# Values multiplied in six groups a unit (3, 3, 3, 3, 2, 2 tiles) in place of eight groups of two, in a decoder layer on eight cores

## The chip, the cores and the metric

The kernel runs on the eight cores of one Trainium2 chip. Its time is that of the slowest core, in microseconds. The cores share nothing: each computes 512 of the 4096 rows of the output. Below, PE is TensorE, DVE VectorE, ACT ScalarE, POOL GpSimd and SP SyncE, the engine that issues most DMAs.

## The reference

A pre-norm decoder layer on x of shape (2, 2048, 512), with 16 heads of 32. What matters here is the self-attention:

```python
Q = apply_rope(proj(W_q), pos, inv_freq)
K = apply_rope(proj(W_k), pos, inv_freq)
V = proj(W_v)
scores = jnp.einsum('bhqd,bhkd->bhqk', Q, K) / jnp.sqrt(jnp.float32(DK))
attn = jax.nn.softmax(scores, axis=-1)
out = jnp.einsum('bhqk,bhkd->bhqd', attn, V)
out = out.transpose(0, 2, 1, 3).reshape(b, s, D)
return out @ W_o.T
```

It is added to x. A cross-attention over 77 context rows with a GELU, and a linear layer with weights of +1 and -1, scale, bias and clip follow, each behind a layer norm and each added to x.

## The kernel before

A core owns 512 queries and all 2048 keys of its batch. After the projections (up to about 125 us), the attention runs in `attend`. Its work is cut into eight **units** (`UNITS`): a unit is one half of the queries (256) with one chunk of four heads. A unit has 16 **steps** (`KT`), one for each tile of 128 keys, so there are 128 steps (`NSTEP`); step s belongs to unit s // 16 and is its tile k = s % 16.

What a step does:
- **Scores** (`scores(s, half)`, L1226): keys by queries for two heads at a time, two float16 products of 256 columns into one of three PSUM banks (`SC_BANKS`). A step has two such halves. Half number n waits on the semaphore `ex` until the exponential of half n - 3 has been taken, since it writes into the same bank.
- **Exponentials** (ACT, L1328): one of 128x512 for each half, from the bank into one of six slots of `pr` (`NP`). The first of a step waits until the values of the step six before have been multiplied (`pv`) and its add is done (`ps_p`).
- **Values** (`values(s)`, L1250): for each of the four heads a float32 product of a 128x32 piece of `v_all` with the exponentials, to 32 rows of the PSUM bank `OV`. The four stand side by side in columns of the array. In the profile every float32 product counts as two instructions, so a tile is 8 of them.
- **Sums of the rows**: POOL adds up the exponentials of nine tiles of a unit (`pool_tiles`: 0, 1, 3, 4, 6, 7, 9, 10, 12) in `psum_p` (L1480); the others get four products with a matrix of ones on PE (L1235, `row_sums`), and so does `psum_p` at the end. In the last unit DVE adds six tiles too (`dve_tiles`).
- **Bursts for the maxima** (`Maxima.burst`, L336): the row maxima of later units are estimated from four row-tiled products of 512 columns into four banks (`RING`). DVE reduces all four in one instruction (`Maxima.reduce`, L346), and the next burst waits for it (`ring.freed`). The bursts of the attention stand at steps `later_at(j)` = 2, 4, 6, 8, 11, 13, 15, 17, 20, ..., 107, between the two halves of scores of their step.

All engines run lists written out in this code; no scheduler decides. PE's list is: half 0 of the scores, what `STEP_USES[s]` holds (a burst, or work of the tail), half 1, and then in some steps a group of values. `VALUES_LAG` = 2 says that a tile is multiplied two steps after its scores at the earliest, `VALUES_AT_ONCE` = 2 that a group has two tiles: at every odd step s the tiles of steps s - 3 and s - 2. Tiles 14 and 15 of a unit so fall at step 1 of the next one. ACT copies the unit's sums out of `OV` (`evacuate`, L1309) ahead of the exponentials of step `EVACUATE_AT` = 2 of the next unit; the first values of the next unit wait for that (`od_ok`). DVE inverts the sums in four parts (L1382), POOL multiplies (L1463), ACT and POOL split the result into two float16 parts (L1314, L1458).

In steps 109 and 110 PE also runs twelve products each of the output projection of the first half of the queries (L946), and up to step 125 more of the tail.

Of the kernel before, what the change touches and what calls it, by code (L numbers as in the profile page):

```python
# [41 lines left out]
KT = S // P  # L42
# [22 lines left out]
def pool_tiles(u):  # L65

    return (0, 1, 3, 4, 6, 7, 9, 10, 12) if u < NU - 1 else (0, 1, 3, 5, 7, 9, 11, 13)


def dve_tiles(u):  # L70

    return () if u < NU - 1 else (2, 4, 6, 8, 10, 12)
# [8 lines left out]
def adds_before(tiles, u):  # L81
    return sum(max(0, len(tiles(i)) - 1) for i in range(u))
# [35 lines left out]
SPARE = (NSTEP - 6) % NP  # L118
IDLE_PRODUCTS = 10
VALUES_LAG = 2  # L120
VALUES_AT_ONCE = 2
EVACUATE_AT = VALUES_LAG + VALUES_AT_ONCE - 2


NTAB = 3
# [8 lines left out]
def after(eng, sem, count):  # L134

    if count > 0:
        eng.wait_ge(sem, count)
# [7 lines left out]
def unit(u):  # L145
    return UNITS[u]
# [1003 lines left out]
def attend(block, sb, sem, proj, evac, ps, ident, v_all, mxs, stacks, ring, late, out):  # L1150


    with ExitStack() as st:
# [25 lines left out]
        @block.sync  # L1179
        def _(sp):  # L1180
            for ok in stacks.ones_ok:
                sp.wait_ge(ok, 1)
            sp.wait_ge(proj, 2 * len(JOBS) + KT)
            sp.wait_ge(late.signed, 1)
            sp.wait_ge(late.w_lo, 1)
            sp.dma_start(ks[1][MR:MR + 1, :, :], ks[0][MR:MR + 1, :, :]).then_inc(ks1_ones, 16)
            events = [(0, "high", CH - 1), (0, "late", 0), (NSTEP, "out", 0)]
            events += [(max(0, KT * (first_unit(i) - 1)) + 0.25, "keys", i) for i in range(1, len(CHUNK_OF_LOAD))]
            events += [(USE_AT["mm", u, 0, 0][1] + 0.5, "row", u) for u in range(1, NU)]
            for _, kind, u in sorted(events):  # L1190
                if kind == "late":
                    late.load(sp)
                elif kind == "high":
                    stacks.load_high_keys(sp, u)
                elif kind == "keys":
                    if u >= 2:

                        sp.wait_ge(sc, 2 * KT * first_unit(u - 1))
                    stacks.load_keys(sp, u)
                elif kind == "row":  # L1200
                    mxs.store(sp, qs, u)
                else:
                    tl.store(sp, 0)
            tl.store(sp, 1)
            sp.wait_ge(tl.o_out, 16 * NT * HALVES)

        @block.tensor
        def _(pe):
            def scores(s, half):
                u, k = s // KT, s % KT  # L1210
                f, c = unit(u)
                if half == 0 and s == 0:
                    for ok in stacks.ones_ok:
                        pe.wait_ge(ok, 1)
                    pe.wait_ge(stacks.qs_in, stacks.QUERY_LOADS)
                if half == 0 and s == KT * first_unit(1):
                    pe.wait_ge(ks1_ones, 16)
                if half == 0 and k == 0:
                    pe.wait_ge(mxs.m_in[u % 2], mxs.ROW * (u // 2 + 1))
                    stacks.wait_keys(pe, u)  # L1220
                after(pe, ex, 2 * s + half - len(SC_BANKS) + 1)
                if 2 * s + half < len(SC_BANKS):
                    pe.wait_ge(evac, KT - len(T_BANKS) + 2 * s + half + 1)
                for i in range(2):
                    h = 2 * half + i
                    ins = pe.matmul(ps[:, sc_bank(s, half), i * QH:(i + 1) * QH], ks[load_of(u) % 2][:, h, k * P:(k + 1) * P],  # L1226
                                    qs[:, f, c * HC + h, :], start=True, stop=True)
                ins.then_inc(sc, 1)

            def heads(sums):  # L1230
                return [sums[:, h * QH:(h + 1) * QH] for h in range(HC)]

            def row_sums(p, bank, col, start):
                for h in range(HC):
                    ins = pe.matmul(ps[h * DK:(h + 1) * DK, bank, col:col + QH], ones[:, :], p[h],  # L1235
                                    start=start, stop=start, skip_group_check=True, tile_position=(0, h * DK))
                return ins

            def values(s):
                u, k = s // KT, s % KT  # L1240
                c = unit(u)[1]
                p = [pr[:, s % NP, h // 2, (h % 2) * QH:(h % 2 + 1) * QH] for h in range(HC)]
                if s == 0:
                    pe.wait_ge(evac, KT)
                if k == 0:
                    after(pe, od_ok, u)
                pe.wait_ge(ex, 2 * s + 2)
                for h in range(HC):
                    d0 = (c * HC + h) * DK
                    ins = pe.matmul(ps[h * DK:(h + 1) * DK, OV, 0:QH], v_all[:, k, d0:d0 + DK], p[h],  # L1250
                                    start=(k == 0), stop=(k == KT - 1), skip_group_check=True, tile_position=(0, h * DK))
                if k not in pool_tiles(u) + dve_tiles(u):
                    ins = row_sums(p, OV, QH, False)
                if k == KT - 1 and dve_tiles(u):
                    pe.wait_ge(ps_d, adds_before(dve_tiles, u + 1))
                    ins = row_sums(heads(psum_d[:, :]), OV, QH, False)
                if k == KT - 1:
                    pe.wait_ge(ps_p, adds_before(pool_tiles, u + 1))
                    ins = row_sums(heads(psum_p[:, u % 2, :]), OV, QH, False)
                ins.then_inc(pv, 1)  # L1260

            def do(use):
                if use.kind == "mm":
                    mxs.burst(pe, use)
                elif use.kind == "wo":
                    tl.attention_out(pe, 0, use.t, range(CH), use)
                elif use.kind == "ff":
                    tl.feed_forward(pe, 1, use.t, use)
                else:
                    {"xt": tl.turn, "ctx": tl.context_scores, "co": tl.context_out}[use.kind](pe, use)  # L1270
# [8 lines left out]
            for s in range(NSTEP):  # L1279
                scores(s, 0)  # L1280
                for use in STEP_USES[s]:
                    do(use)
                for t in range(NT):
                    if s == EARLY_OUT[t]:
                        tl.attention_out(pe, 1, t, range(CH - 2))
                scores(s, 1)
                if s >= VALUES_LAG and s % VALUES_AT_ONCE == VALUES_AT_ONCE - 1:
                    for i in range(max(0, s - VALUES_LAG - VALUES_AT_ONCE + 1), s - VALUES_LAG + 1):
                        values(i)
            values(NSTEP - 2)  # L1290
            values(NSTEP - 1)
            for use in STEP_USES[NSTEP]:
# [12 lines left out]
        def _(act):  # L1305
            def evacuate(u):
                act.wait_ge(pv, KT * (u + 1))
                after(act, on_ok, u - 1)
                act.activation(od[:, u % 2, :], ps[:, OV, :], ACT.Copy).then_inc(od_ok, 1)  # L1309

            def high(u):
                for n, c, _, q in parts(u):
                    act.wait_ge(on_ok, n + 1)
                    act.activation(aP[:, 0, c, q], aT[:, c, q], ACT.Copy).then_inc(a_hi, 1)  # L1314

            for s in range(NSTEP):
                u, k = s // KT, s % KT
                if u >= 1 and k == EVACUATE_AT:
                    evacuate(u - 1)
# [39 lines left out]
        def _(dve):  # L1359
# [24 lines left out]
            def multiply_last(part):  # L1384
                _, c, here, q = part
                n = len(invert_at(NU - 1))
                dve.wait_ge(rc_ok, n * (NU - 1) + here.stop * n // QH)
                dve.tensor_tensor(aT[:, c, q], ps[:, OV, here], rc[:, here], ALU.mult).then_inc(on_ok, 1)
# [166 lines left out]
```

## Time and profile before

| | |
|---|---|
| three timed runs | 365.31, 385.68, 402.33 us; median 385.68 |
| the profiled execution | 361.62 us, its span 359.8 us on the slowest core (7) |
| spans of the eight cores | 352.3 to 359.8 us |
| PE busy | 327.1 us (91%) |
| DVE busy | 262.6 us (73%) |
| POOL busy | 248.2 us (69%) |
| ACT busy | 203.7 us (57%) |
| mean granted clock of PE, by core | 0.975 to 0.994 |

A share of busy time is an average over stages. The chain of work that ended last runs over PE for 69% of the span, over DVE for 9%, over POOL for 8% and over ACT for 4%. A matmul's time in the profile includes its way through the array, so two that follow each other overlap; the distance from start to start tells what one costs.

### The profile page before, as it was taken

Reading aid. Unit: us, or ns where it says so; the run is one execution under the profiler, and the core shown is the slowest. Engines: PE = TensorE matmul, PEld = TensorE weight load, DVE = VectorE, ACT = ScalarE, POOL = GpSimd, SP = SyncE. Lnnn points to the kernel's source line nnn. Section 1 sums busy time; section 2 is a strip of 40 time slices with the busy share of each in tenths; the row PEclk is TensorE's granted clock in tenths of the full one; section 3 lists DMA queues with packets and bytes.
Section 4 is the critical chain, followed back from the end, with each engine's and each line's share of the span. In section 5 each row is a group of like instructions: output and inputs, shape, how many; then the busy total and the mean of one; then the engine's idle time right before and its main releaser. Section 6 shows DMA issues by size and latency. Waiting matters only on the chain.

```text
span 359.8 us, 7442 instructions; the slowest of 8 cores (352.3 to 359.8 us)
## 1 busy us (share of the span) xinstructions
PE 327.1 (91%) x2960; PEld 157.2 (44%) x2960; DVE 262.6 (73%) x270; ACT 203.7 (57%) x371; POOL 248.2 (69%) x160
## 2 busy tenths in 40 slices
PE   4688999999999989999998999999999999897683
PEld 1434555443333334444443444444444445544341
DVE  4868797757778787778776577876977942793885
ACT  1433775233124277687876667677777738865320
POOL 7117889899304079679799598798896975995231
PEclk9898999999999999999999899999999999998997
DMA  7998174626995029700801600706208000000002
GB/s 141 264 333 287 64 223 130 198 93 164 226 213 131 2 64 236 148 2 2 179 0 40 138 2 17 159 3 134 44 2 177 2 1 4 2 0 2 0 29 89
DMA packets 18570, 35.50 MB, mean 99 GB/s; under 512 B 2187, under 2 KB 11675, under 8 KB 17640
## 3 DMA queue, kind: packets, MB, share of 16 engines
q1 hardware_dynamic: 18536, 35.02, 38.7%
q8 instruction: 24, 0.39, 0.5%
q14 instruction: 10, 0.08, 0.1%
HBM read 28.69 MB, written 6.29 MB: 97 GB/s over the span
## 4 chain that ended last, share of the span: by engine, by line
PE 69%; DVE 9%; POOL 8%; DMA 4%; ACT 4%; issue 3%; SPq 2%; DVEq 0%; POOLq 0%; ACTq 0%
PE ps L1226 13%; PE ps L1250 12%; PE ps L653 12%; PE ps L682 11%; PE ps L1235 7%; POOL psum_p L1480 6%; PE ps L336 6%; DVE rmax L346 6%; DMA v_all<-in_wq 4%; ACT pr L1328 3%; PE ps L946 2%; PE ps L617 1%; SPq L450 1%; PE ps L989 1%; PE ps L958 1%
## 5 line engine op out<-in xcount | busy, mean ns | idle before, releaser
L346 DVE TENSOR_REDUCE rmax<-ps 128x4 f32<-128x2048 f32 x64 | 146.8, 2293 | 49.6 <-PE ps L336 49.6
L1328 ACT ACTIVATE pr<-ps 128x512 f32<-128x512 f32 x256 | 136.7, 602 | 41.4 <-PE ps L1226 40.9
L1480 POOL TENSOR_TENSOR psum_p<-psum_p,pr 128x1024 f32<-128x1024 f32 x55 | 132.7, 2413 | 18.8 <-ACT pr L1328 13.4
L1226 PE MATMUL ps<-qs,ks 97*128 97x256 f16 x512 | 79.2, 275 | 5.2 <-ACT pr L1328 4.5
L1250 PE MATMUL ps<-pr,v_all 128*32 128x256 f32 x1024 | 73.1, 388 | 2.1 <-ACT pr L1328 2.1
L1226 PEld LDWEIGHTS ps<-qs,ks 97*128 97x128 f16 x512 | 39.1, 97 | 51.2 <-ACT pr L1328 32.4
L682 PE MATMUL ps<-wvT,xT 128*128 128x512 f16 x192 | 44.4, 380 | 0.0
L653 PE MATMUL ps<-xT,wkT 128*128 128x512 f16 x192 | 43.1, 379 | 0.9 <-DVE xT L538 0.9
L1250 PEld LDWEIGHTS ps<-pr,v_all 128*32 128x32 f32 x1024 | 26.9, 109 | 27.1 <-issue 10.1
L1480 POOL TENSOR_TENSOR psum_p<-pr 128x1024 f32<-128x1024 f32 x8 | 18.9, 2363 | 22.3 <-ACT pr L1328 22.3
L1235 PE MATMUL ps<-pr,ones 128*32 128x256 f32 x408 | 32.3, 389 | 0.0
L336 PE MATMUL ps<-km,qm 32*128 32x512 f16 x256 | 25.3, 383 | 5.4 <-DVE rmax L346 4.4
L653 PEld LDWEIGHTS ps<-xT,wkT 128*128 128x128 f16 x192 | 18.6, 98 | 21.7 <-DVE wkT L514 1.2
L682 PEld LDWEIGHTS ps<-wvT,xT 128*128 128x128 f16 x192 | 17.5, 98 | 22.7 <-issue 3.9
L731 ACT ACTIVATE v_all<-ps 128x512 f32<-128x512 f32 x16 | 9.5, 595 | 30.1 <-PE ps L682 30.1
L806 POOL TENSOR_TENSOR pair<-by_cos,pair 128x1024 f16<-128x1024 f32 x10 | 21.3, 2137 | 0.0
L801 POOL TENSOR_TENSOR by_cos<-by_cos,by_sin 128x512 f32<-128x512 f32 x10 | 13.4, 1343 | 10.6 <-DVE by_sin L552 10.6
L726 ACT ACTIVATE pair<-by_cos 128x1024 f16<-128x1024 f32 x10 | 10.5, 1053 | 14.0 <-POOL by_cos L802 7.9
L1382 DVE RECIPROCAL rc<-od 128x64 f32<-128x64 f32 x28 | 15.1, 538 | 4.6 <-ACT od L1309 4.6
L336 PEld LDWEIGHTS ps<-km,qm 32*128 32x128 f16 x256 | 7.4, 90 | 23.7 <-issue 23.7
L1235 PEld LDWEIGHTS ps<-pr,ones 128*32 128x32 f32 x408 | 13.6, 112 | 9.1 <-issue 0.6
L719 ACT ACTIVATE xT<-ps 128x512 f16<-128x512 f32 x16 | 9.3, 596 | 13.9 <-PE ps L617 13.7
(116 smaller groups left out, 318.3 us busy)
## 6 DMA issues: line engine op xcount, KB each, us to landing
ks<-k_scr SPq DMA_DIRECT2D x21, 512.0 KB, 8.8
k_scr<-pair SPq DMA_DIRECT2D x32, 128.0 KB, 2.3
xin<-in_x SPq DMA_DIRECT2D x2, 1024.0 KB, 15.7
qs<-q_scr SPq DMA_DIRECT2D x6, 256.0 KB, 9.5
km<-k_scr SPq DMA_DIRECT2D x3, 512.0 KB, 14.5
xin<-in_x SPq DMA_DIRECT2D x2, 512.0 KB, 5.8
v_all<-in_wk SPq DMA_DIRECT2D x2, 512.0 KB, 10.8
tab<-in_cos SPq DMA_DIRECT2D x4, 256.0 KB, 15.3
```

The costliest lines, as they stand in the source:

```text
L336: ins = pe.matmul(self.ring.ps[:, RING[0] + h, :], self.stacks.qm[rows, c, f * QH + use.qt * P:f * QH + (use.qt + 1) * P], self.stacks.km[ ...
L346: dve.tensor_reduce(self.rmax[:, use.u % 2, :, use.qt, use.kb], self.ring.ps[:, RING[0]:RING[0] + HC, :], AX_X, ALU.max).then_inc(self.rin ...
L653: ins = pe.matmul(ps[:, into, :], wT[m][:, r, c, col:col + P], xT[:, k, n, c, :], start=(c == 0 and i == 0), stop=(c == CH - 1 and i == 2))
L682: ins = pe.matmul(ps[:, into, :], xT[:, r, n, c, t * P:(t + 1) * P], wT[2][:, k, c, :], start=(c == 0 and j == 0), stop=(c == CH - 1 and j ...
L801: pool.tensor_tensor(by_cos[:, q % 3, 0, :], by_cos[:, q % 3, 0, :], by_sin[:, q % 2, 1, :], ALU.subtract).then_inc(re_ok, 1)
L806: pool.tensor_tensor(pair[:, q % 2, 1, :, :], by_cos[:, q % 3, :, :], pair[:, q % 2, 0, :, :], ALU.subtract).then_inc(plo, 1)
L1226: ins = pe.matmul(ps[:, sc_bank(s, half), i * QH:(i + 1) * QH], ks[load_of(u) % 2][:, h, k * P:(k + 1) * P], qs[:, f, c * HC + h, :], star ...
L1235: ins = pe.matmul(ps[h * DK:(h + 1) * DK, bank, col:col + QH], ones[:, :], p[h], start=start, stop=start, skip_group_check=True, tile_posi ...
L1250: ins = pe.matmul(ps[h * DK:(h + 1) * DK, OV, 0:QH], v_all[:, k, d0:d0 + DK], p[h], start=(k == 0), stop=(k == KT - 1), skip_group_check=T ...
L1328: act.activation(pr[:, s % NP, half, :], ps[:, sc_bank(s, half), :], ACT.Exp, scale=SM_SCALE).then_inc(ex, 1)
L1382: dve.reciprocal(rc[:, q0:q0 + w], sums).then_inc(rc_ok, 1)
L1480: pool.tensor_tensor(acc, first, pr[:, s % NP, :, :].rearrange("p a n -> p (a n)"), ALU.add).then_inc(ps_p, 1)
```

## The change

```diff
-VALUES_AT_ONCE = 2
-EVACUATE_AT = VALUES_LAG + VALUES_AT_ONCE - 2
+VALUE_GROUPS = ((0, 1, 2), (3, 4, 5), (6, 7, 8), (9, 10, 11), (12, 13), (14, 15))
+EVACUATE_AT = VALUES_LAG
...
                 scores(s, 1)
-                if s >= VALUES_LAG and s % VALUES_AT_ONCE == VALUES_AT_ONCE - 1:
-                    for i in range(max(0, s - VALUES_LAG - VALUES_AT_ONCE + 1), s - VALUES_LAG + 1):
-                        values(i)
+                if s >= VALUES_LAG:
+                    last = s - VALUES_LAG
+                    for group in VALUE_GROUPS:
+                        if group[-1] == last % KT:
+                            for k in group:
+                                values(last - last % KT + k)
```

A group is multiplied two steps after the scores of its last tile. In a unit the groups stood behind steps 3, 5, 7, 9, 11, 13, 15 and 17 (step 1 of the next unit), and stand now behind steps 4, 7, 10, 13, 15 and 17. `EVACUATE_AT` is 2 as before. The lists of ACT, DVE, POOL and SP hold the same instructions in the same order.

PE at the start of the attention, steps 2 to 6 (the first row is scores of steps 0 to 2; a score half is 2 matmuls, a burst 4, a tile of values 4 here). Before:

```order
L1226 MATMUL ps<-qs,ks 128x256 x10
L336 MATMUL ps<-km,qm 128x512 x4
L1226 MATMUL ps<-qs,ks 128x256 x6
L1250 MATMUL ps<-pr,v_all 32x256 x8
L1226 MATMUL ps<-qs,ks 128x256 x2
L336 MATMUL ps<-km,qm 128x512 x4
L1226 MATMUL ps<-qs,ks 128x256 x6
L1250 MATMUL ps<-pr,v_all 32x256 x4
L1235 MATMUL ps<-pr,ones 32x256 x4
L1250 MATMUL ps<-pr,v_all 32x256 x4
```

Now:

```order
L1226 MATMUL ps<-qs,ks 128x256 x10
L336 MATMUL ps<-km,qm 128x512 x4
L1226 MATMUL ps<-qs,ks 128x256 x8
L336 MATMUL ps<-km,qm 128x512 x4
L1226 MATMUL ps<-qs,ks 128x256 x2
L1250 MATMUL ps<-pr,v_all 32x256 x12
L1235 MATMUL ps<-pr,ones 32x256 x4
L1226 MATMUL ps<-qs,ks 128x256 x6
```

The group between the bursts of steps 2 and 4 is gone, and the first group stands behind the second burst with three tiles.

PE in the fifth unit, from behind the last row sums of the fourth (steps 66 to 74). Before:

```order
L1235 MATMUL ps<-psum_p,ones 32x256 x4
L1226 MATMUL ps<-qs,ks 128x256 x6
L336 MATMUL ps<-km,qm 128x512 x4
L1226 MATMUL ps<-qs,ks 128x256 x2
L1250 MATMUL ps<-pr,v_all 32x256 x8
L1226 MATMUL ps<-qs,ks 128x256 x6
L336 MATMUL ps<-km,qm 128x512 x4
L1226 MATMUL ps<-qs,ks 128x256 x2
L1250 MATMUL ps<-pr,v_all 32x256 x4
L1235 MATMUL ps<-pr,ones 32x256 x4
L1250 MATMUL ps<-pr,v_all 32x256 x4
L1226 MATMUL ps<-qs,ks 128x256 x6
```

Now:

```order
L1235 MATMUL ps<-psum_p,ones 32x256 x4
L1226 MATMUL ps<-qs,ks 128x256 x6
L336 MATMUL ps<-km,qm 128x512 x4
L1226 MATMUL ps<-qs,ks 128x256 x6
L1250 MATMUL ps<-pr,v_all 32x256 x12
L1235 MATMUL ps<-pr,ones 32x256 x4
L1226 MATMUL ps<-qs,ks 128x256 x2
L336 MATMUL ps<-km,qm 128x512 x4
L1226 MATMUL ps<-qs,ks 128x256 x8
L336 MATMUL ps<-km,qm 128x512 x4
L1226 MATMUL ps<-qs,ks 128x256 x2
L1250 MATMUL ps<-pr,v_all 32x256 x12
```

The bursts of steps 69 and 71 had a group between them and have four score halves alone now; a group of three tiles stands on either side.

## Rows read from the trace of the kernel before

**Rows 1.** Page, costly groups: line, operands, count, busy, mean, idle before
```profile
L346 DVE TENSOR_REDUCE rmax<-ps 128x4 f32<-128x2048 f32 x64 | 146.8, 2293 | 49.6 <-PE ps L336 49.6
L1226 PE MATMUL ps<-qs,ks 97*128 97x256 f16 x512 | 79.2, 275 | 5.2 <-ACT pr L1328 4.5
L336 PE MATMUL ps<-km,qm 32*128 32x512 f16 x256 | 25.3, 383 | 5.4 <-DVE rmax L346 4.4
```
**Rows 2.** Timeline of PE, steps 8 to 11: start, duration, line, [idle before]
```profile
136.91 0.40 PE L336 MATMUL ps<-km,qm 32*128 32x512 f16 x4
137.24 0.83 PE L1226 MATMUL ps<-qs,ks 97*128 97x256 f16 x6
137.99 1.07 PE L1250 MATMUL ps<-pr,v_all 128*32 128x256 f32 x16
139.00 0.83 PE L1226 MATMUL ps<-qs,ks 97*128 97x256 f16 x6
139.86 0.40 PE L336 MATMUL ps<-km,qm 32*128 32x512 f16 x4
140.19 0.39 PE L1226 MATMUL ps<-qs,ks 97*128 97x256 f16 x2
140.51 0.64 PE L1250 MATMUL ps<-pr,v_all 128*32 128x256 f32 x8
```
**Rows 3.** Timeline of PE and ACT, steps 71 to 73
```profile
234.20 1.07 PE L1250 MATMUL ps<-pr,v_all 128*32 128x256 f32 x16
235.08 0.61 PE L1235 MATMUL ps<-pr,ones 128*32 128x256 f32 x8
235.63 0.83 PE L1226 MATMUL ps<-qs,ks 97*128 97x256 f16 x6
236.06 1.57 ACT L1328 ACTIVATE pr<-ps 128x512 f32<-128x512 f32 x3 [0.89 <-PE ps L1226]
...
236.71 0.39 PE L1226 MATMUL ps<-qs,ks 97*128 97x256 f16 x2 [0.25 <-ACT pr L1328]
```
**Rows 4.** Timeline of DVE: the reduction between the bursts of rows 2
```profile
137.42 2.29 DVE L346 TENSOR_REDUCE rmax<-ps 128x4 f32<-128x2048 f32 x1 [0.66 <-PE ps L336]
```
**Rows 5.** Timelines of PE and ACT: start and end of the fifth unit
```profile
226.87 0.83 PE L1226 MATMUL ps<-qs,ks 97*128 97x256 f16 x6
227.64 0.40 PE L336 MATMUL ps<-km,qm 32*128 32x512 f16 x4
...
250.64 0.83 PE L1226 MATMUL ps<-qs,ks 97*128 97x256 f16 x6
...
227.01 0.60 ACT L1309 ACTIVATE od<-ps 128x512 f32<-128x512 f32 x1 [1.35 <-PE ps L1235]
227.50 2.06 ACT L1328 ACTIVATE pr<-ps 128x512 f32<-128x512 f32 x4
```
**Rows 6.** Timeline of ACT in the third unit; chain of waits in the last
```profile
196.38 0.42 ACT L1314 ACTIVATE aP<-aT 128x256 f16<-128x256 f32 x1 [2.07 <-POOL aT L1463]
...
313.00 3.35 POOL psum_p L1480
...
319.80 2.37 POOL psum_p L1480
```
**Rows 7.** PE in core 7, its clock (third from the right), then PE and clock in core 2
```profile
197.34 0.88 PE L1226 MATMUL ps<-qs,ks 97*128 97x256 f16 x4 [1.30 <-ACT pr L1328]
...
198.80 0.88 PE L1250 MATMUL ps<-pr,v_all 128*32 128x256 f32 x8
...
202.78 0.83 PE L1226 MATMUL ps<-qs,ks 97*128 97x256 f16 x6
...
200.00:202.00 2.00, 2.00 (x25) 0.95 (x21) 0.96 (x1) 0.00 (x0) 2.00 (x1) 0.50 1.02 211
...
191.48 0.88 PE L1226 MATMUL ps<-qs,ks 97*128 97x256 f16 x4 [1.32 <-ACT pr L1328]
...
194.00:196.00 2.00, 2.00 (x32) 1.03 (x24) 1.10 (x1) 0.63 (x2) 2.00 (x1) 1.00 1.06 221
```
**Rows 8.** Timeline of PE, step 109: products of the output projection
```profile
289.49 2.76 PE L946 MATMUL ps<-woT,aP 128*128 128x512 f16 x12
```

## Prediction

> **What bounds the kernel now.** I read the page's part on costly groups first [rows 1]. TensorE (PE) carries the most work, and what it waited for is small: 4.5 us on ScalarE (ACT) before scores and 4.4 us on VectorE (DVE) before the maximum products. The work of the change lies in the 128 attention steps, so I then read the timeline of PE there. It is an even beat of three things: scores of half a step (L1226, 2 matmuls), a burst of four row-tiled products for the row maxima (L336), and groups of values (L1250, with row sums L1235 for tiles that neither POOL nor DVE adds).
>
> From rows 2 and 3 each piece has a price, start to start:
> - score halves: three take 0.76 us (137.24 to 137.99 is 0.75), one ahead of something else 0.33 us. So 0.215 us a half and 0.11 us for the change to another kind of product.
> - a burst: 0.33 us [rows 2].
> - a group: two tiles without row sums 137.99 to 139.00, 1.01 us [rows 2]; two tiles and one row sum 234.20 to 235.63, 1.43 us [rows 3]. A block of four products takes 0.435 us, so a group of n blocks takes 0.125 + 0.435 n.
>
> Two waits stand close behind. The first is the reduction on DVE. A burst at 136.91 is read from 137.42 on, for 2.29 us [rows 4], and the next burst, into the same four banks, starts at 139.86: 2.95 us between bursts is the floor. PE's own work between those bursts was 0.33 + 0.75 + 1.01 + 0.76 = 2.85 us. The two are balanced. A burst comes every 2 or 3 steps, and today each interval holds a group.
>
> The second is ACT. Scores have three banks, so the fourth half after a group waits for the first exponential. Rows 3 show it: scores start at 235.63, the first exponential at 236.06 (0.43 later), three exponentials take 1.57 us, so one starts every 0.49 us and each lasts 0.60; the fourth half starts at 236.71, 1.08 us after the first. A fifth may then start at 1.57 and a sixth at 2.06. Two steps between groups are four halves and lose little to this; three steps are six halves.
>
> **What the change removes.** The first twelve tiles of a unit go from six groups to four; the last two groups stay where they are. No product, exponential, add or DMA is removed or added, and the orders of ACT, POOL, DVE and SP are the same. Two groups fewer in a unit save two changes of kind each: 0.125 + 0.11 = 0.235 us a group, 0.47 us a unit, 3.8 us over eight units.
>
> The row shows about 0.11 us at each change between whole-array scores and column-tiled values [rows 2]. By the Trainium skill, TensorEngine Tiling (Array Packing), Key Properties, changing the tiling mode drains the TensorE. By that alone the 16 groups removed would make the kernel faster by the 3.8 us above; the trace agrees that a change costs something, and that rule is the rival "fewer changes win" below.
>
> **What it adds: longer gaps between groups.** (1) Six halves between groups meet ACT's pace. After a group of 1.87 us (three tiles, one row sum: four blocks) ACT has drained its banks, and six halves take 2.06 + 0.33 = 2.39 us, where PE alone needs 1.4 plus 0.44 for each burst. (2) Some intervals between bursts now hold no group. There PE has only 0.33 + four halves, about 1.6 us with the wait for ACT, against the floor of 2.95: about 1.2 us idle that nothing fills.
>
> Worked out for the fifth unit (steps 64 to 79), in us after 226.87, where its predecessor's last group ends [rows 5]. Halves of step 66 at 0 and 0.22, 67 at 0.43, burst at 0.77 (227.64 in the trace). ACT copies the sums out first, so the first exponential starts at 0.63 (227.50) and the next half at 1.28, then 1.77 and 2.26. Group of tiles 0 to 2: 2.58 to 4.45. Half 4.45, burst 4.77, halves 5.10, 5.32, 5.53 and, after an exponential, 6.18. The next burst has to wait for DVE until 4.77 + 2.95 = 7.72: the empty interval. Half 8.05, group 8.37 to 10.24. Halves from 10.24, the fourth and fifth held by ACT at 11.32 and 11.81, burst 12.14, half 12.47, group 12.80 to 14.66. Three halves, burst 15.42, halves 15.75, 16.22, 16.71, group 17.03 to 18.90. Half, burst 19.22, three halves, group of two tiles 20.30 to 21.73. Half, burst 22.17, three halves, last group (five blocks, 2.30) 23.25 to 25.55. The trace has this point at 250.64, that is 23.77 [rows 5]. So the unit takes **1.8 us** more, saved changes already counted.
>
> The sum over the units:
> - Units of steps 16 to 31 and 48 to 111 (five of them) have one empty interval each and the same groups; the place of the bursts shifts by a step or two. Taken as 1.8 each: 9.0 us. The bound below is 0.47 us gained each, if neither wait binds; above, two empty intervals each, 3.0.
> - The first unit has two empty intervals (bursts of steps 2 and 4, of 11 and 13): 1.8 + 1.2 = 3.0.
> - Third unit: its end is set by POOL. ACT sat 2.07 us until POOL's product [rows 6], behind a run of adds, and then PE waited 1.30 us [rows 7]. The added time falls partly into that wait: 0.5, between 0 and 1.8.
> - Last unit: from 313.00 POOL's adds are the chain of waits [rows 6]. There are no bursts, so only ACT's pace counts and POOL covers it: 0, at most 1. The seventh unit has two runs of twelve projection products (2.76 us each, [rows 8]) that let ACT catch up in its second half, but its first half is as in the others, and the 1.8 is kept.
>
> Sum 9.0 + 3.0 + 0.5 = **12.5 us**. The profiled execution took 361.62 us (span 359.8 and 1.8 around it), so 374.1 us, 3.5% slower. That execution lies below all three timed runs (365.31, 385.68, 402.33), which spread by 10% on their own. The forecast for the median takes the ratio: 385.68 x 374.1 / 361.62 = **399 us**.
>
> Nothing else moves. The exponentials reuse six slots, and the oldest tile of a group is now 4 steps old when multiplied, so no exponential waits for a group that it did not wait for before. If that cover were gone, ACT would wait for PE and PE for ACT at every group. POOL's adds wait for exponentials alone, and those come later by what PE loses.
>
> **Rivals.** All on the scale of the profiled execution, then by the ratio 1.067.
> - *Lumps cost* (the forecast), 374.1, or 399. Its own range is +7 to +18 us. Chance 0.60.
> - *Fewer changes win.* Neither wait binds, since an ACT or DVE lead built up in one interval is spent in the next; PE's work decides and only the 0.47 us a unit remain: 361.6 - 3.8 = 357.8, or 382. For it: PE waited under 10 us in all for the two [rows 1]. Against it: the burst's banks hold one burst, the scores' three halves, so no lead longer than that can be kept. It decides if the empty intervals show under 0.3 us of idle. Chance 0.08.
> - *Covered.* The waits appear, but POOL's pace and the waits already there in more units than the third take them in, so that only two units keep their 1.8 us: about +4 us, 365.6, or 390. For it: the chain in rows 6. Against: POOL has idle time in most units. Chance 0.15.
> - *The clock falls.* An idle stretch of 1.30 us on PE was followed by a granted clock of 0.50, the 1.2 GHz level [rows 7]; the group begun at 198.80 took until 202.78, 3.98 us for 2.30, so 1.7 us lost. The empty intervals leave 1.2 us idle each, seven of them outside the third unit: 12.5 + 7 x 1.7 = 24.4, so 386.0, or 412. Against: core 2 idled 1.32 us at the same place, and its clock stayed at 1.00 [rows 7]. Chance 0.17. The Trainium skill, TensorE: Matmul & The Clock Gate, A second HAM failure mode: psum-queue depth-cycling, says that frequent short idles between groups of matmuls can make the clock swing between its two levels; the trace has both outcomes of one such idle, on two cores.
>
> **How the numbers follow.** Slower by over 2% is over +7.7 us (2% is about what a measurement of this kernel can tell from no change). The forecast lies above it in nine cases of ten (0.54), the clock rival wholly (0.17), "covered" in one of ten (0.015): 0.73. Faster by over 2% would need -7.2 us, twice what the saved changes give: 0.03. The rest, 0.24, is no change. The range: the cases run from 382 to 412 on the median's scale. Since the runs of before spread from 365 to 402, a median of three may also fall close to the profiled execution's own scale, where the forecast is 374; the lower end is put at 372 for that and the upper at 414.
>
> **What would show it.** In the profile after: groups of three tiles of 1.87 us; the burst of step 71 and its like exactly 2.95 us after the one before, with about 1.2 us of idle on PE put down to DVE L346 (in all 4.4 us now, about 12 after); waits of scores on ACT up from 4.5 us to some 15; a unit of about 25.6 us instead of 23.8; ACT's and DVE's busy time unchanged. It is wrong if units take 23.3 us, or if bursts keep 2.95 us apart with no idle.

## The result, and the profile after

The changed kernel is **slower: 1.056 times** the time before, interval 1.043 to 1.069. Its five runs have a median of 381.67 us (380.09 to 402.59), the five of the former kernel then 380.41 (359.11 to 402.33). The plain medians hide the loss, because in part of the executions the cores of one die (four of the eight cores) run at a lower clock, whatever the kernel; the ratio compares executions without that, and "by die" below is the mean span of four cores of a die without it. On that footing the former kernel takes 359 to 365 us and the changed one 380 to 382.

Costly groups of core 7 (span 372.7 us, to 359.8 before; mean granted clock 0.977, to 0.976 before); columns as in [rows 1]:

```profile
L346 DVE TENSOR_REDUCE rmax<-ps 128x4 f32<-128x2048 f32 x64 | 146.8, 2293 | 65.7 <-PE ps L336 65.7
L1226 PE MATMUL ps<-qs,ks 97*128 97x256 f16 x512 | 84.6, 279 | 8.8 <-ACT pr L1331 5.0
L336 PE MATMUL ps<-km,qm 32*128 32x512 f16 x256 | 25.8, 392 | 10.6 <-DVE rmax L346 10.5
```

DVE does the same work in the same time and waits 16 us more for it. PE's wait for DVE ahead of a burst went from 4.4 to 10.5 us. The wait for ACT (5.0 us) looks hardly changed, but it counts idle of PE's array after a matmul has run out; the delay itself shows from start to start, below.

PE in the fifth unit, steps 66 to 73 and the unit's end (in [rows 5] it began at 226.87 and ended at 250.64); lines are shifted by 3 behind the edit:

```profile
233.44 0.83 PE L1226 MATMUL ps<-qs,ks 97*128 97x256 f16 x6
234.20 0.40 PE L336 MATMUL ps<-km,qm 32*128 32x512 f16 x4
234.72 1.37 PE L1226 MATMUL ps<-qs,ks 97*128 97x256 f16 x6
236.02 1.50 PE L1250 MATMUL ps<-pr,v_all 128*32 128x256 f32 x24
237.34 0.61 PE L1235 MATMUL ps<-pr,ones 128*32 128x256 f32 x8
237.88 0.39 PE L1226 MATMUL ps<-qs,ks 97*128 97x256 f16 x2
238.21 0.40 PE L336 MATMUL ps<-km,qm 32*128 32x512 f16 x4
238.54 0.83 PE L1226 MATMUL ps<-qs,ks 97*128 97x256 f16 x6
239.62 0.39 PE L1226 MATMUL ps<-qs,ks 97*128 97x256 f16 x2 [0.25 <-ACT pr L1331]
...
241.16 0.40 PE L336 MATMUL ps<-km,qm 32*128 32x512 f16 x4 [1.15 <-DVE rmax L346]
241.49 0.39 PE L1226 MATMUL ps<-qs,ks 97*128 97x256 f16 x2
241.82 1.50 PE L1250 MATMUL ps<-pr,v_all 128*32 128x256 f32 x24
243.14 0.61 PE L1235 MATMUL ps<-pr,ones 128*32 128x256 f32 x8
243.68 0.83 PE L1226 MATMUL ps<-qs,ks 97*128 97x256 f16 x6
244.76 0.88 PE L1226 MATMUL ps<-qs,ks 97*128 97x256 f16 x4 [0.25 <-ACT pr L1331]
...
259.01 0.83 PE L1226 MATMUL ps<-qs,ks 97*128 97x256 f16 x6
```

All that the prediction's step by step account of this unit (the ledger, below) named is there. A group of three tiles and a row sum takes 236.02 to 237.88, 1.86 us. The bursts of steps 69 and 71 stand 241.16 - 238.21 = 2.95 us apart with nothing to fill the gap, and PE idles 1.15 us. Of the five halves behind the next group, the fourth starts 1.08 us after the first (244.76 - 243.68), and it and the fifth take ACT's pace. The unit takes 259.01 - 233.44 = 25.57 us, where the ledger gave 25.55 and the former kernel took 23.77.

What the ledger left out shows around the first empty interval. Timeline of PE in core 7:

```profile
127.50 0.62 PE L336 MATMUL ps<-km,qm 32*128 32x512 f16 x4 [1.18 <-DVE rmax L346]
128.05 0.61 PE L1226 MATMUL ps<-qs,ks 97*128 97x256 f16 x2
128.59 2.79 PE L1250 MATMUL ps<-pr,v_all 128*32 128x256 f32 x24
131.15 1.08 PE L1235 MATMUL ps<-pr,ones 128*32 128x256 f32 x8
132.16 1.40 PE L1226 MATMUL ps<-qs,ks 97*128 97x256 f16 x6
```

Busy time by stretch in the same core; the granted clock is the third column from the right:

```profile
128.00:130.00 2.00, 2.00 (x22) 0.86 (x22) 1.77 (x1) 0.60 (x1) 1.86 (x2) 0.50 0.42 86
130.00:132.00 2.00, 2.00 (x24) 0.66 (x16) 0.52 (x1) 0.00 (x0) 1.80 (x1) 0.50 0.99 281
...
134.00:136.00 2.00, 1.99 (x30) 1.05 (x32) 1.99 (x1) 1.85 (x4) 1.05 (x1) 1.00 1.05 150
```

Behind the idle 1.18 us the clock stands at 0.50, the 1.2 GHz level, and the same group takes 128.59 to 132.16, 3.57 us in place of 1.86. In this core it happened at three of the eight empty intervals (steps 4, 42 and 58). In cores 6, 2 and 3 of the same execution it happened at four, five and five of them, in core 2 at steps 4, 42, 58, 87 and 103; there the burst behind the idle time already takes 0.61 us in place of 0.40:

```profile
266.60 0.61 PE L336 MATMUL ps<-km,qm 32*128 32x512 f16 x4 [1.15 <-DVE rmax L346]
```

### The profile page after: what moved, and what is told of

Read it like the earlier page. It is cut to its first block, busy times and chain, and to the rows that moved or that the text cites. A ratio compares the mean times of both kernels' runs of the same rounds, so it can differ in the third digit from the quotient of the medians.

```text
span 400.4 us, 7442 instructions; the slowest of 8 cores (372.7 to 400.4 us)
## 1 busy us (share of the span) xinstructions
PE 360.8 (90%) x2960; PEld 163.0 (41%) x2960; DVE 263.7 (66%) x270; ACT 202.0 (50%) x371; POOL 249.3 (62%) x160
## 4 chain that ended last, share of the span: by engine, by line
PE 72%; ACT 8%; DVE 8%; POOL 5%; issue 4%; DMA 1%; DVEq 0%; POOLq 0%; ACTq 0%
PE ps L1250 16%; PE ps L653 16%; PE ps L682 13%; PE ps L1226 10%; ACT pr L1331 7%; PE ps L1235 6%; DVE rmax L346 6%; PE ps L336 5%; POOL psum_p L1483 4%; PE ps L617 2%; PE ps L946 2%; DMA xin<-in_x 1%; PE ps L612 1%; PE ps L989 1%; PE ps L1276 1%
## 5 line engine op out<-in xcount | busy, mean ns | idle before, releaser
L1226 PE MATMUL ps<-qs,ks 97*128 97x256 f16 x512 | 86.2, 283 | 8.2 <-ACT pr L1331 4.5
L1250 PE MATMUL ps<-pr,v_all 128*32 128x256 f32 x1024 | 76.3, 429 | 1.6 <-ACT pr L1331 1.6
L1226 PEld LDWEIGHTS ps<-qs,ks 97*128 97x128 f16 x512 | 37.2, 99 | 62.6 <-ACT pr L1331 31.5
L682 PE MATMUL ps<-wvT,xT 128*128 128x512 f16 x192 | 53.2, 436 | 0.0
L653 PE MATMUL ps<-xT,wkT 128*128 128x512 f16 x192 | 51.3, 431 | 1.2 <-DVE xT L538 1.2
L1250 PEld LDWEIGHTS ps<-pr,v_all 128*32 128x32 f32 x1024 | 30.8, 119 | 30.8 <-issue 15.6
L1235 PE MATMUL ps<-pr,ones 128*32 128x256 f32 x408 | 34.4, 411 | 0.0
L653 PEld LDWEIGHTS ps<-xT,wkT 128*128 128x128 f16 x192 | 20.6, 108 | 27.4 <-issue 24.5
L538 DVE TENSOR_TENSOR xT<-ps,xT 128x512 f16<-128x512 f32 x16 | 11.0, 690 | 13.7 <-ACT xT L719 13.6
L845 POOL TENSOR_TENSOR woT<-xin,woT 128x2048 f16<-128x2048 f32 x1 | 4.1, 4065 | 24.0 <-ACT xin L839 24.0
```

The source lines that it names most:

```text
L538: dve.tensor_tensor(xT[:, 1, n, c, :], ps[:, T_BANKS[c], :], xT[:, 0, n, c, :], ALU.subtract).then_inc(xlo, 1)
L653: ins = pe.matmul(ps[:, into, :], wT[m][:, r, c, col:col + P], xT[:, k, n, c, :], start=(c == 0 and i == 0), stop=(c == CH - 1 and i == 2))
L682: ins = pe.matmul(ps[:, into, :], xT[:, r, n, c, t * P:(t + 1) * P], wT[2][:, k, c, :], start=(c == 0 and j == 0), stop=(c == CH - 1 and j ...
```

## The experiments

**1. DVE's floor loosened.** The same edit in both kernels:

```diff
-dve.tensor_reduce(self.rmax[...], self.ring.ps[:, RING[0]:RING[0] + HC, :], AX_X, ALU.max)
+dve.tensor_reduce(self.rmax[...], self.ring.ps[:, RING[0]:RING[0] + HC, 0:256 if use.u >= EARLY_UNITS else 512], AX_X, ALU.max)
```

> The changed kernel, with DVE's reductions of the attention bursts reading 256 of the 512 columns of each bank (part of the row maxima is left out). The least distance of two bursts should fall from 2.95 to about 1.8 us, so that an interval without values has next to no idle PE. Empty intervals as the cause: 1.2 us of idle goes in each of eight, with the clock dips behind them, so this kernel is 10 to 18 us faster than the changed one (about 380, to 362 to 370), and stands 3 to 8 us above the former kernel with the same short reductions. ACT's pace as the main cause: at most 3 us faster than the changed kernel.

> The former kernel with the same short reductions. Its beat was 2.85 us of PE work against a floor of 2.95, so little goes: 0 to 4 us faster than the former kernel. If DVE was in truth the bound before, 5 us or more faster.

Measured: the changed kernel with short reductions 363.48 to 364.56 us, ratio to the former kernel 1.012 (1.000 to 1.024); the former kernel with them 354.66 us in one run. So the reductions' length is worth some 17 us to the changed kernel and about 5 to the former one (358.95 and 360.57 beside it). About half of the loss goes. The other half stays: the two short versions are 9.4 us apart by these runs, 359.7 to 350.9 by die. That is more than the 3 to 8 I gave, and the former kernel gained more than the 4 us allowed: DVE's floor had cost it something too. The fifth unit says how much, by the start of the scores behind it: 247.80 - 223.41 = 24.39 us in the changed kernel with short reductions and 241.90 - 218.95 = 22.95 in the former one (core 5 in both), against 25.57 and 23.77. The floor took 0.8 us of the unit before and 1.2 after. Not all of the 17 us is time spent waiting: in cores 1 and 7 of the changed kernel with short reductions the clock did not fall once in the attention, and in the six others once, in the first unit.

**2. ACT's pace loosened, and both.** The same edit in both kernels, then together with the one above:

```diff
-act.activation(pr[:, s % NP, half, :], ps[:, sc_bank(s, half), :], ACT.Exp, scale=SM_SCALE).then_inc(ex, 1)
+w = UQ // 2 if s < NP else 256
+act.activation(pr[:, s % NP, half, 0:w], ps[:, sc_bank(s, half), 0:w], ACT.Exp, scale=SM_SCALE).then_inc(ex, 1)
```

> The former kernel, where from step 6 on every exponential takes 256 of its 512 columns (the other half of the exponentials is left out). An exponential should take about 0.4 us and start every 0.28, so ACT no longer holds a fourth half of scores. Four halves between groups lost little to ACT, DVE's floor of 2.95 us stays: 0 to 4 us faster than the former kernel (about 360), all that beyond it would be ACT's or the stall of the third unit.

> The changed kernel with the same short exponentials. ACT's pace over six halves as a cause of its own: the waits on ACT go, the empty intervals keep theirs and grow to about 1.5 us (nothing else fills them), and the time falls by 3 to 7 us from 380, so that it stays 8 to 14 us above the former kernel with short exponentials. If the empty intervals alone were the cause, it falls as little as the former one.

> The former kernel with short reductions and short exponentials: both waits loosened. PE's own work should bound the attention, 352 to 355 us.

> The changed kernel with both waits loosened. If the two waits are the whole loss, only the saved changes of kind are left of the change: 2 to 4 us FASTER than the former kernel with both short (0.47 us a unit), and no idle of PE over 0.5 us in the first seven units. If a group of three costs something of its own on PE, it is as slow or slower than the former one.

Spans by die; the former kernel, unedited, stands at 360.2 on the chip of the last two rows. The first row is from experiment 4.

| | former | changed | difference |
|---|---|---|---|
| unedited (another chip) | 357.7 | 377.1 | +19.4 |
| short reductions (a third chip) | 350.9 | 359.7 | +8.8 |
| short exponentials | 359.2 | 365.5 | +6.3 |
| both | 353.6 | 353.9 | +0.3 |

Shortening ACT alone gives the former kernel 1 us and the changed one 11.6 by this table. I had given the changed kernel 3 to 7 and expected it to stay 8 to 14 above the former one: both are missed. Its empty intervals still idle as I said (1.37 us before the burst at 238.32 in core 3, for 1.5).

The spans make the end of the story look simpler than it is. The attention of one core each, split into its first seven units and the last:

| | seven units, former | changed | difference | last unit, former | changed |
|---|---|---|---|---|---|
| unedited | 175.5 | 193.7 | +18.2 | 27.0 | 27.1 |
| short reductions | 170.7 | 179.4 | +8.7 | 28.6 | 27.1 |
| short exponentials | 173.0 | 181.7 | +8.7 | 29.3 | 25.5 |
| both | 166.6 | 171.0 | +4.4 | 28.5 | 25.5 |

(Former: cores 5, 0, 3 and 1; changed: cores 7, 1, 3 and 1. The last row is 125.44 to 292.02 to 320.47, and 126.45 to 297.43 to 322.95.) The 193.7 us hold three falls of the clock. With short exponentials the last unit takes 3 to 4 us more in the former kernel than in the changed one. In core 1 of the former kernel with both, PE waits there for DVE, in the cross-attention that runs beside the last unit, and the clock falls behind it, at 306.4; the changed kernel has neither there. Whether its groups or its later arrival spare it the wait is open.

```profile
305.59 0.81 PE L975 MATMUL ps<-ctxr,gT 77*128 77x512 f16 x3 [1.82 <-DVE gT L1115]
```

So the +0.3 hides a loss in the first seven units, most of which the last one gives back. Where the change acts, three quarters of the loss go with both waits loosened, and 4.4 us of 18.2 stay; one fall of the clock in the first unit, in the changed kernel alone, is part of them. Neither of the two waits is the cause alone. A group of three costs nothing of its own on PE: in the changed kernel with both short, the group at 230.97 ends at 232.84, 1.87 us.

The gain of 2 to 4 us that I expected of the last kernel did not come; by the number alone, "as slow" was what I had put down for a group of three that costs something of its own, and only the 1.87 us above speaks against it. Its fifth unit shows a wait that is left; timeline of PE, steps 69 to 73, core 1:

```profile
228.43 0.40 PE L336 MATMUL ps<-km,qm 32*128 32x512 f16 x4
228.75 1.26 PE L1226 MATMUL ps<-qs,ks 97*128 97x256 f16 x8
230.31 0.40 PE L336 MATMUL ps<-km,qm 32*128 32x512 f16 x4 [0.30 <-DVE rmax L346]
230.65 0.39 PE L1226 MATMUL ps<-qs,ks 97*128 97x256 f16 x2
230.97 1.50 PE L1250 MATMUL ps<-pr,v_all 128*32 128x256 f32 x24
...
232.84 1.53 PE L1226 MATMUL ps<-qs,ks 97*128 97x256 f16 x10
```

Ten score products now follow each other with no wait for ACT, but the reduction of half the columns still sets the bursts 1.88 us apart, and the empty interval still holds less work than that. PE waited for these reductions 10 times, 3.5 us together, and in the former kernel with both 2 times, 1.2 us. The two waits were made shorter, not taken away. That the 2.3 us between them and the 3.8 us of saved changes should balance is not shown.

**3. A group in every interval.** Steps of the groups written out, one behind each burst, of two or three tiles as the bursts are two or three steps apart:

```diff
+VALUES_AT = (2, 4, 6, 8, 11, 13, 15, 17, 20, 22, 24, 26, 29, 31, 33, 35, 38, 40, 42, 44, 47, 49, 51, 53, 56, 58, 60, 62, 65,
+             67, 69, 71, 74, 76, 78, 81, 83, 85, 87, 89, 92, 94, 97, 100, 102, 104, 106, 109, 111, 113,
+             115, 117, 119, 121, 123, 125, 127)
...
+                if s in VALUES_AT:
+                    i = VALUES_AT.index(s)
+                    for tile in range(VALUES_AT[i - 1] - VALUES_LAG + 1 if i else 0, s - VALUES_LAG + 1):
+                        values(tile)
```

> Groups placed by the bursts: one group of values in each interval between two bursts, of two tiles where the interval has two steps and three where it has three (57 groups in place of 48 in the changed kernel and 64 in the former). Empty intervals as the cause: no idle of PE over 0.5 us on DVE, no clock dips from it, and a time at that of the former kernel, from -3 to +3 us. If groups of three cost by ACT's pace wherever they stand: +4 to +8 us over the former.

By die it takes 360.9 us and the former kernel 355.8 on the same chip: +5 us. Its fifth unit, which has no empty interval, takes 248.12 - 223.61 = 24.51 us, 0.7 more than before. My -3 to +3 is missed, and the number is that of the other reading, +4 to +8 by ACT's pace. The trace of that unit (core 5) names DVE as well:

```profile
240.49 0.40 PE L338 MATMUL ps<-km,qm 32*128 32x512 f16 x4 [0.47 <-DVE rmax L348]
```

The interval ahead of this burst holds a group, but one of two tiles without row sums, and that is less work than DVE's floor of 2.95 us. By size this wait is most of the 0.7 us. Nor did all idle of over 0.5 us on DVE go, as I had said: it is 0.93 at 125.10, in the first unit, and 1.06 at 288.69, ahead of the projection products. An interval with a group is not yet a full one.

**4. The idle stretches filled.** In each empty interval, ahead of the second burst, ten products into the bank that the next scores overwrite:

```diff
+FILL_AT = (4, 13, 26, 42, 58, 71, 87, 103)
+FILL_PRODUCTS = 10
...
+            def fill(s):
+                u, k = s // KT, s % KT
+                f, c = unit(u)
+                after(pe, ex, 2 * s + 1 - len(SC_BANKS) + 1)
+                for n in range(FILL_PRODUCTS):
+                    pe.matmul(ps[:, sc_bank(s, 1), 0:QH], ks[load_of(u) % 2][:, 2, k * P:(k + 1) * P],
+                              qs[:, f, c * HC + 2, :], start=True, stop=True)
...
                 scores(s, 0)
+                if s in FILL_AT:
+                    fill(s)
```

> The changed kernel with ten more score products of 256 columns (their result is overwritten by the real ones) ahead of the second burst of each of the eight empty intervals, where PE waits 1.15 us for DVE. If the idle stretch costs only itself, this is 8 to 10 us slower than the changed kernel by the products that don't fit, or equal where they fit: 0 to +9 us. If the fall of the clock behind the idle stretch is worth the 7 us by which the measured loss exceeds the sum of the waits, the clock stays at 1.00 there and the kernel is 2 to 6 us faster than the changed one, at 374 to 378.

It takes 374.60 and 375.37 us, ratio to the former kernel 1.042 (1.031 to 1.053). The changed kernel had 380.09 to 381.67 on another chip, so both were run on one:

> The changed kernel once more, beside the next one on one chip. 12.5 us of waits and about 7 us of clock: 378 to 382, with about eight idle stretches of 1.15 us on DVE and some of them followed by a granted clock of 0.50.

> The changed kernel with products that fill PE's idle stretch in the empty intervals. If the clock's falls are the part that the sum of waits left out: 4 to 7 us faster than the changed kernel on the same chip, a mean clock of 0.98 to 1.00 on undisturbed cores, and unit lengths equal to the ledger's (25.6 us for the fifth). If the falls come from elsewhere, equal to the changed kernel.

By die 377.1 us for the changed kernel (mean clock 0.962) and 372.3 for the filled one (0.981), from six runs each (means of 376.3 to 378.3 and of 371.4 to 373.0 us): **4.8 us faster with 80 more products**. The fifth unit of the filled kernel, core 0, at the place of the idle stretch:

```profile
232.27 0.39 PE L1228 MATMUL ps<-qs,ks 97*128 97x256 f16 x2 [0.25 <-ACT pr L1343]
232.76 1.27 PE L1237 MATMUL ps<-qs,ks 97*128 97x256 f16 x10
233.96 0.40 PE L338 MATMUL ps<-km,qm 32*128 32x512 f16 x4
234.28 0.39 PE L1228 MATMUL ps<-qs,ks 97*128 97x256 f16 x2
234.61 1.50 PE L1260 MATMUL ps<-pr,v_all 128*32 128x256 f32 x24
...
251.80 0.39 PE L1228 MATMUL ps<-qs,ks 97*128 97x256 f16 x2
```

The ten products lie where PE idled; the unit takes 251.80 - 226.09 = 25.71 us, 0.14 more than unfilled at full clock. What is won is the clock alone: this core's mean is 0.999.

**5. Fewer and smaller groups of three; groups of one.** The same table of groups with other numbers:

```diff
-VALUE_GROUPS = ((0, 1, 2), (3, 4, 5), (6, 7, 8), (9, 10, 11), (12, 13), (14, 15))
+VALUE_GROUPS = ((0, 1), (2, 3, 4), (5, 6), (7, 8, 9), (10, 11), (12, 13), (14, 15))
```
```diff
+VALUE_GROUPS = tuple((k,) for k in range(KT))
```

> Seven groups a unit, of 2, 3, 2, 3, 2, 2 and 2 tiles: two of three tiles in place of four, three empty intervals in place of eight. Waits that grow with the number of three-step gaps: about half of the loss, 4 to 9 us over the former kernel. If only empty intervals count: 3 of 8 of it, and a fifth unit (which has none) at 23.5 to 23.8 us. If any group of three breaks the beat: 10 us or more.

> Sixteen groups a unit of one tile each. PE's changes of kind cost 0.235 us a group, eight more a unit are 1.9 us, and the waits now in a unit (about 1.5 us) go in return: 0.4 us a unit, 1 to 8 us over the former kernel, with next to no idle of PE on ACT or DVE. If ACT's and DVE's waits weigh more than the changes, it is faster than the former kernel; if the changes cost as I price them and the waits don't go, +12 us or more.

By die, on the chip where the former kernel takes 357.7 and the changed one 377.1: seven groups 365.7 (+8.0 us), sixteen groups 364.0 (+6.3 us). Both are inside what I gave. With seven groups the fifth unit, which has no empty interval, takes 253.17 - 229.60 = 23.57 us, 0.2 LESS than with eight. The fourth to the sixth unit, none of which has one, take 277.03 - 206.15 = 70.88 us in core 0, where the former kernel took 270.92 - 199.29 = 71.63 in core 5: 0.75 less, and three saved groups at 0.235 us would give 0.7. So groups of three pay where they leave no interval empty (PE's waits moved as well, and the run does not separate the two). The loss sits in the units with an empty interval, the first, second and seventh (the second, steps 16 to 31: 180.66 - 153.90 = 26.76 us, a fall of the clock included). That is what I had put down for "only empty intervals count", with 3 of 8 of 19.4 us, 7.3, and a fifth unit at 23.5 to 23.8. The two gaps of three steps that experiment 3 has in a unit are no loss here, so such gaps alone do not explain its cost. With sixteen, a unit takes 253.36 - 228.54 = 24.82 us, 1.05 more than before; PE waited 3.0 us on ACT and 3.0 on DVE in the whole attention, so here the changes of kind are the likeliest cost.

Timeline of PE with groups of one, steps 66 to 68, core 0: a tile without row sum takes 231.44 - 230.87 = 0.57 us, 0.435 of it the four products and the rest the change back.

```profile
230.22 0.39 PE L336 MATMUL ps<-km,qm 32*128 32x512 f16 x4
230.54 0.39 PE L1226 MATMUL ps<-qs,ks 97*128 97x256 f16 x2
230.87 0.64 PE L1250 MATMUL ps<-pr,v_all 128*32 128x256 f32 x8
231.44 0.61 PE L1226 MATMUL ps<-qs,ks 97*128 97x256 f16 x4
```

No version beat the former kernel.

## Why the prediction was right, and where a size was off

**Direction and mechanism: right.** Forecast slower by 3.5% with a chance of 0.73, measured 5.6%. The two waits named, and the clock that falls at one of them, are most of the loss: in the first seven units +18.2 us becomes +4.4 with both loosened (experiment 2).

**The prices of PE's pieces: right.** 1.86 us for a group of four blocks (forecast 1.87), 2.95 us between bursts, 1.15 us idle in an empty interval (1.2), 1.08 us to the fourth half. One sign was missed: waits of scores on ACT were to go from 4.5 us to some 15, and the page has 5.0. The delay is there from start to start, but the idle time on the page does not carry it.

**The fifth unit: right to 0.02 us** (25.55 and 25.57). The second: 179.41 - 153.50 = 25.91, where 23.96 was its length before, +1.95 for 1.8.

**Third unit and last unit, taken as 0.5 and 0: 0.1 each.** In the filled kernel (core 0, no fall of the clock in its attention) the third takes 200.50 - 174.96 = 25.54 us, and in core 5 of the former kernel, whose clock did not fall either, 199.29 - 173.82 = 25.47. The last takes 27.09 us in core 7 (342.67 - 315.58), and 326.05 - 299.06 = 26.99 in core 5 before.

**The seventh unit: the step "its first half is as in the others, and the 1.8 is kept" was wrong.** It takes 315.58 - 284.42 = 31.16 us in core 7, where it took 28.14: +3.0. I took the projection products of step 109 as a time in which ACT catches up, and did not ask what they wait for. Timeline of core 7:

```profile
299.75 2.29 DVE L346 TENSOR_REDUCE rmax<-ps 128x4 f32<-128x2048 f32 x1 [1.06 <-PE ps L336]
...
302.10 2.76 PE L946 MATMUL ps<-woT,aP 128*128 128x512 f16 x12 [1.06 <-DVE rmax L346]
```

They write into the bursts' banks, so they wait for the last reduction, like a burst. Before, a group stood between; now none does. It was a ninth empty interval.

**The sum of the waits, 12.5 us: right, by errors that cancel.** At full clock the attention takes 335.74 - 119.43 = 216.3 us in core 0 of the filled kernel and 326.05 - 123.61 = 202.4 in core 5 of the former one, 13.9 more. The filling itself costs about 0.14 us an interval (second, fifth, sixth and seventh unit, filled against unfilled), some 1 us in all, an estimate. That leaves 12.9 us of waits. The seventh unit has 1.2 more than its term, and the third and the fourth 0.4 less each; that the total comes within 0.4 us is partly luck.

**What the sum lacked is the clock, a term set to nothing.** By die the change costs 19.4 us, so some 6.5 are not waits (an estimate, since the 12.9 are from single cores). Filling the idle stretches took 4.8 of them away, after paying for the products. I had the clock as a rival in which every empty interval pays 1.7 us (24.4 us in all) or none. Neither is what happens: it fell at three to five of eight, depending on the core, and a fall cost that much (3.57 us for a group of 1.86). The likeliest case should have carried a part of it.

**"Fewer changes win": wrong here.** The saving may be real: with seven groups, the three units without an empty interval take 0.75 us less than before, for 0.7 by my price. No run shows it as a gain over the whole kernel. With groups of one, changes do cost: 1.05 us a unit for eight more of them, less the waits that they fill. By the Trainium skill, TensorEngine Tiling (Array Packing), Key Properties, a change of tiling mode drains the TensorE; by that rule the trace agrees with 0.11 to 0.14 us at each change, but it was too small to decide.

**On the scale of the median** the forecast of 399 us was too high by 17 (381.67), since it multiplied the former median of 385.68 by the ratio, and that median was that of three executions spread over 37 us. The sum's own scale gave 374.1, for the 380 to 382 of the changed kernel. The ratio was the part to trust. That 381.67 lies in the range owes something to its lower end, which was put down for such a median.

## What to carry to other kernels

An engine that feeds two others through small rings, banks that are written again as soon as they have been read (three banks here, and one set of four), keeps them busy by the evenness of its list, not by its total. Making groups larger saves changes on that engine and opens gaps that are longer than the rings; count, for each ring, how many of its items stand between two groups, and let no interval between two items of the slower ring hold less work than the slower engine takes for one (2.95 us here). That includes the first other user of the ring's banks at the end of its run. Where that holds, larger groups can pay, as in three units of the version with seven groups.

When such an interval can't be avoided, price the idle stretch twice: its length, and a share of the times at which the clock falls behind it.

## What the hardware showed that was not expected

Products whose result is thrown away made the kernel faster. Eighty of them, of 256 columns each, in eight idle stretches of about 1.15 us, raised the mean granted clock by die from 0.962 to 0.981 and took 4.8 us off. The Trainium skill, TensorE: Matmul & The Clock Gate, A second HAM failure mode: psum-queue depth-cycling, says that frequent short idles between groups of matmuls can make the clock swing between its levels; by that rule the trace agrees, with idles of 1.15 us.

The fall is not tied to the idle stretch alone: of eight alike, three to five in a core came with a granted clock of 0.50 and the others did not. The filled kernel still has one in the first unit in three of its eight cores, and in two others one at the projection products of step 109, where 1.06 us of idle was left unfilled. What decides between them stays open.

Halving the columns that DVE reduces (2048 to 1024) brought the distance of two bursts from 2.95 to 1.88 us, so 1.07 us for half the columns. The reduction itself went from 2.29 to 1.23 us; the rest of the distance, the way from the burst to DVE and back, stayed at 0.66 and 0.65 us.
